# Attention in a Flamingo block: V as the stationary side in two column halves, exponentials per head, stages reordered

## The chip, the core and the metric

The kernel runs on one core of a Trainium2 chip. Its engines work side by side and meet through semaphores: TensorE (PE, matrix products and transposes into PSUM), VectorE (DVE), ScalarE (ACT), GpSimd (POOL) and SyncE (SP, which issues transfers). The metric is the device time of one execution in microseconds; lower is better.

## The reference

Two blocks follow one another on x, 8 sequences of 256 rows of 256 numbers. The first block aligns a context to x by dynamic time warping and adds a quantised feed-forward. The second is what the change touches:

```python
x = x + jnp.tanh(g_xattn[1]) * _L1_xattn_ref(_layernorm(x, axis=-1), ctx_1024, ...)
x = x + jnp.tanh(g_ffn[1]) * _L1_ffn_ref(_layernorm(x, axis=-1), ...)

# _L1_xattn_ref: 12 heads of 64, tab_x is the context of 77 rows
kv_in = layernorm(tab_x, tab_g, tab_b)
q = layernorm(layernorm(x, vid_g, vid_b) @ Wq, q_g, q_b)
k = layernorm(kv_in @ Wk, k_g, k_b)
v = kv_in @ Wv
q, k, v = (split(q) * scale, split(k), split(v))
attn = jax.nn.softmax(jnp.einsum('bhid,bhjd->bhij', q, k), axis=-1)
out = jnp.einsum('bhij,bhjd->bhid', attn, v)
return out.transpose(0, 2, 1, 3).reshape(...) @ Wo + bo
```

`_L1_ffn_ref` sends each row to the best two of eight experts; the logits of that choice are computed within the attention stage. All numbers are float32.

## The kernel before

The kernel has five stages: align, ffn, attention, route and experts. x stays on the chip as 16 tiles of 128 rows. `align` has prepared the keys and V for all eight sequences (`m.kT`, `m.v`; V of a head has 64 columns and a 65th of ones).

In `attention` each tile goes through a chain of short steps, each on one engine:

- `stats` (DVE), `rstd` (POOL), `norm` (DVE), `turn_x` (PE), `copy_x` (ACT): normalise x and transpose it.
- `query` (PE): 128 x 768 in banks 2 and 3. `query_stats`, `rstd_q`, `query_norm`: its norm. `turn_q`, `copy_q`: transposed in six blocks.
- `scores` (PE): 12 heads x 77 in banks 0 and 1, two heads in one product, with a block-diagonal copy of the keys that POOL prepares (`next_keys`).
- `shift` (DVE): the maximum of each head, and the difference, for all heads in one instruction each. `exponent` (ACT): one exponential of 924 columns.
- `turn_p(0)`, `turn_p(1)` with `copy_p`: the weights of six heads each transposed to 77 x 128 (`pT`).
- `values(0)`, `values(1)` (PE): pT of a head is stationary, V with its column of ones moves (65 columns), so the result has a row per row of x, and the sum of the weights in the 65th column. `average` (DVE) divides by it.
- `turn_o`, `copy_o`: the result transposed in six blocks. `output` (PE), in bank 2; `add_out` and `add_x` (DVE): bias and residual.
- `stats_y`, `rstd_y`, `norm_y`, `turn_y`, `copy_y`, `logits`, `keep_logits`: the norm of the sum, and the eight logits.

The order of the work on each engine is written out by `pipeline`: it takes a list of (stage, lag) and in turn k issues the stages in the order of the list, each for tile k - lag. Each stage begins with its waits on semaphores that count the tiles done. An engine works through its list strictly, so a waiting stage holds up all that follow it in the list. A PSUM bank that two stages share shows as a wait: query of a tile waits until what last stood in banks 2 and 3 has been read.

Of the kernel before, what the change touches and what calls it, by code (L numbers as in the profile page):

```python
# [1052 lines left out]
def attention(nc, ctx, m, a):  # L1053
# [10 lines left out]
    qn, qT, prob, o, oT = pair(INNER), pair(INNER), pair(HEADS * S), pair(INNER), pair(INNER)  # L1064
# [16 lines left out]
    stq, mvq, rq, top, rden = pair(12), pair(2), pair(1), arena.take(P, HEADS), arena.take(P, HEADS)  # L1081
# [10 lines left out]
    names = ("st mv v r t1 h xT hT k0 q stq mvq vq rq qg qn qT qTc kb S top sub exp PT PTc PV rden o oT oTc out o1 x3 "  # L1092
# [6 lines left out]
    q_ps = m.bank(2, 2)[:, :, 0:HALF]  # L1099
    t_ps = m.bank(4, 2)[:, :, 0:HALF]  # L1100
    p_ps = m.bank(6, 2)[:, :, 0:HALF]
    PVW = DH + 1

    pv_ps = [m.bank(3)[:, 0, 0:6 * PVW].rearrange("p (h e) -> p h e", h=6),
             m.bank(2)[:, 0, 0:6 * PVW].rearrange("p (h e) -> p h e", h=6)]

# [9 lines left out]
    with nc.Block() as block:  # L1116
# [23 lines left out]
        def _(pool):  # L1140
# [42 lines left out]
            pipeline(pool, [(rstd, 0), (rstd_q, 2), (next_keys, 3), (rstd_y, 5)], TILES, HEAD)  # L1183

        @block.scalar
        def _(act):
# [30 lines left out]
            def copy_y(t, p):  # L1217

                wait(q["yp"], t + 1)
                wait(q["xT"], cap(t + 6))  # L1220
# [3 lines left out]
            pipeline(act, [(copy_x, 2), (copy_q, 3), (copy_y, 7), (copy_p(0), 4), (copy_o, 5), (copy_p(1), 4),  # L1224
                           (exponent, 3)], TILES, HEAD)

        @block.tensor
        def _(pe):
# [13 lines left out]
            def turn_y(t, p):  # L1242
# [3 lines left out]
                wait(q["PTc"], cap(t + 3) * 2)  # L1246
# [5 lines left out]
            def logits(t, p):  # L1252

                if isinstance(t, int) and t == 0:
                    wait(q["ldg"], 64)
                wait(q["yT"], t + 1)
                wait(q["qg"], cap(t + 6))
                wait(q["o"], cap(t + 3) * 2)
                wait(q["lg"], t)
                for k in range(KD):  # L1260
                    mm = pe.matmul(m.bank(2)[:, 0, D:D + NE], yT[p][:, k * P:(k + 1) * P], wg[:, k, :],
                                   start=(k == 0), stop=(k == KD - 1))
# [13 lines left out]
            def turn_q(t, p):  # L1276
                wait(q["qn"], t + 1)

                if isinstance(t, int):
                    wait(q["qTc"], t)  # L1280
                wait(q["oTc"], t - 2)
# [17 lines left out]
            def turn_p(n):  # L1299
                def stage(t, p):  # L1300
                    wait(q["exp"], t + 1)
                    if not n:
                        wait(q["hT"], cap(t + 3))
                        wait(q["yT"], t - 2)
# [8 lines left out]
            def turn_o(t, p):  # L1313
                wait(q["o"], t * 2 + 2)
                wait(q["qTc"], cap(t + 3))
                for i in range(PAIRS):
                    mm = pe.transpose(t_ps[:, i // 3, i % 3 * P:(i % 3 + 1) * P], o[p][:, i * P:(i + 1) * P],
                                      m.ident)
                mm.then_inc(q["oT"], 1)

            def output(t, p):
                wait(q["oTc"], t + 1)
                wait(q["qg"], cap(t + 4))
                for i in range(PAIRS):
# [4 lines left out]
            def values(n):  # L1329
                def stage(t, p):  # L1330
                    b = (t - p) // 2
                    wait(q["PTc"], t * 2 + n + 1)
                    wait(q["qg"], cap(t + 3))
                    if n:
                        wait(q["o1"], t)
                        wait(q["lg"], t - 2)
                    for i in range(6):
                        mm = pe.matmul(pv_ps[n][:, i, :], pT[:, 6 * n + i, :],  # L1338
                                       m.v[:, bass.ds(b, 1), 6 * n + i, :].rearrange("s b e -> s (b e)"),
                                       start=True, stop=True)  # L1340
                    mm.then_inc(q["PV"], 1)
                return stage

            pipeline(pe, [(turn_y, 7), (turn_x, 2), (turn_q, 3), (query, 2), (turn_p(0), 4), (turn_o, 5), (scores, 3),
                          (turn_p(1), 4), (logits, 7), (output, 5), (values(0), 4), (values(1), 4)],
                     TILES, HEAD)

        @block.vector
        def _(dve):
# [40 lines left out]
            def shift(t, p):  # L1390

                s4 = s_ps.rearrange("p n (h s) -> p n h s", s=S)
                wait(q["S"], t + 1)
                wait(q["sub"], t)
                dve.tensor_reduce(top.rearrange("p (n h) -> p n h", n=2), s4, AX.X, ALU.max).then_inc(q["top"], 1)
                wait(q["top"], t + 1)
                wait(q["PT"], t * 2 - 2)
                dve.tensor_tensor(prob[p].rearrange("p (n h s) -> p n h s", n=2, s=S), s4,
                                  top.rearrange("p (n h) -> p n h", n=2).unsqueeze(3)
                                  .to_broadcast([P, 2, 6, S]), ALU.subtract).then_inc(q["sub"], 1)  # L1400

            def average(t, p):

                for n in range(2):
                    wait(q["PV"], t * 2 + n + 1)
                    wait(q["o"], t * 2 + n - 1)
                    dve.reciprocal(rden[:, 6 * n:6 * n + 6], pv_ps[n][:, :, DH]).then_inc(q["rden"], 1)
                    wait(q["rden"], t * 2 + n + 1)
                    wait(q["oT"], t - 1)
                    dve.tensor_tensor(o[p].rearrange("p (n h e) -> p n h e", n=2, e=DH)[:, n],  # L1410
                                      pv_ps[n][:, :, 0:DH],
                                      rden[:, 6 * n:6 * n + 6].unsqueeze(2).to_broadcast([P, 6, DH]),
                                      ALU.mult).then_inc(q["o"], 1)
# [26 lines left out]
            def keep_logits(t, p):  # L1440

                if isinstance(t, int) and t == 0:
                    wait(q["ldg"], 64)
                wait(q["G"], t + 1)
                wait(q["out"], cap(t + 3))
                dve.tensor_tensor(tile(m.logit, t), m.bank(2)[:, 0, D:D + NE], bg, ALU.add).then_inc(q["lg"], 1)

            pipeline(dve, [(stats, 0), (norm_y, 6), (norm, 1), (query_stats, 2), (shift, 3), (query_norm, 2),
                           (add_out, 5), (keep_logits, 7), (average, 4), (add_x, 5), (stats_y, 5)], TILES, HEAD)
# [458 lines left out]
```

## Time and profile before

| | |
|---|---|
| time, median of three executions | 910.47 us (910.48, 910.47, 901.83) |
| time of the profiled execution | 910.46 us |
| its span, first to last instruction | 908.5 us |
| PE, DVE, ACT busy in the span | 685.6, 562.9, 298.4 us |
| attention's work on PE | from 333.0 to 567.1 us |

Busy time is summed over the instructions of an engine, so it says how much of the span is worked, not what the end waits for. That is seen from a stretch in which the work repeats: in the attention stage one turn of all lists is one tile.

### The profile page before, as it was taken

What the parts mean: (1) busy time and instruction counts of PE and PEld (TensorE: products, weight loads), DVE (VectorE), ACT (ScalarE), POOL (GpSimd) and SP (SyncE); (2) the same over time, 40 slices, a digit from 0 to 9 for tenths busy, and PEclk for the clock granted to TensorE, in tenths of its full rate; (3) what the DMA queues carried; (4) which work ended last, traced back from release to release, by engine and by line L of the source; (5) the groups of instructions that cost most, each with busy time, mean ns of one, the idle gap of its engine ahead of it and who ended that gap; (6) DMA issues with size and microseconds to landing.
All of it is one profiled execution on the core that took longest, in us unless ns stands there. A gap on an engine that the chain in (4) does not pass through costs nothing. (4 is left out here: it accounts for less than half of the span.)

```text
span 908.5 us, 14198 instructions
## 1 busy us (share of the span) xinstructions
PE 685.6 (75%) x4144; PEld 568.0 (63%) x4151; DVE 562.9 (62%) x1464; ACT 298.4 (33%) x512; POOL 265.1 (29%) x443
## 2 busy tenths in 40 slices
PE   4815970455555447999999997059999999999993
PEld 3713530123232225889888986049999999999992
DVE  4568899799999836777777753914333333333331
ACT  5484972277777622333333332000000000000000
POOL 5300240133332022211222111313444444444431
PEclk9999995556766557999999998569999999999997
DMA  8213110300000010000000001946666656666544
GB/s 295 60 27 116 31 17 0 123 0 1 0 1 1 1 48 1 13 24 14 24 24 24 13 24 42 334 146 189 192 187 170 178 174 178 190 191 185 178 117 110
DMA packets 47352, 82.71 MB, mean 91 GB/s; under 512 B 10739, under 2 KB 34091, under 8 KB 46987
## 3 DMA queue, kind: packets, MB, share of 16 engines
q1 hardware_dynamic: 38627, 69.86, 24.0%
q0 software_dynamic: 7488, 10.23, 5.4%
q10 hardware_dynamic: 1184, 1.98, 0.6%
q8 instruction: 26, 0.43, 0.2%
q14 instruction: 27, 0.22, 0.1%
HBM read 69.45 MB, written 13.01 MB: 91 GB/s over the span
## 5 line engine op out<-in xcount | busy, mean ns | idle before, releaser
L1812 PEld LDWEIGHTS banks<-arena,early 128*128 128x128 f32 x1248 | 147.5, 194 | 3.6 <-issue 1.7
L1812 PE MATMUL banks<-arena,early 128*128 128x128 f32 x1248 | 147.9, 277 | 1.1 <-ACT arena L1786 1.1
L1823 PE MATMUL banks<-late,arena 128*128 x624 | 141.0, 379 | 0.0
L1823 PEld LDWEIGHTS banks<-late,arena 128*128 128x128 f32 x624 | 115.6, 190 | 14.2
L1845 DVE TENSOR_TENSOR arena<-banks,arena 128x1024 f32<-128x1024 f32 x39 | 47.8, 1225 | 111.8 <-PE banks L1812 111.8
L1786 ACT ACTIVATE arena<-banks 128x256 f32<-128x256 f32 x39 | 15.0, 384 | 291.0 <-PE banks L1802 291.0
L1774 POOL DMA_INDIRECT sum_dram<-arena x39 | 62.1, 1593 | 29.2 <-POOL arena L1772 29.2
L1853 DVE TENSOR_TENSOR arena<-banks,keep 128x256 f32<-128x256 f32 x39 | 16.6, 425 | 70.8 <-PE banks L1823 70.8
L1272 PE MATMUL banks<-late,arena 128*128 128x384 f32 x128 | 50.4, 542 | 1.2 <-DVE arena L1410 0.6
L916 PE MATMUL banks<-keep,arena 128*128 128x128 bf16 x128 | 16.1, 305 | 45.8 <-ACT arena L872 45.8
L1765 POOL DMA_INDIRECT arena<-y_dram,arena x39 | 40.2, 1032 | 27.7 <-POOL arena L1763 27.7
L575 PE MATMUL banks<-late,arena 128*77 128x384 f32 x128 | 47.0, 525 | 1.3 <-ACT arena L448 1.3
L1325 PE MATMUL banks<-late,arena 128*128 128x256 f32 x192 | 46.9, 395 | 0.6 <-ACT arena L1215 0.6
L1338 PEld LDWEIGHTS banks<-late,arena 77*128 77x128 f32 x384 | 45.3, 192 | 0.8
L1208 ACT ACTIVATE arena<-banks 77x768 f32<-77x768 f32 x32 | 25.8, 807 | 59.1 <-PE banks L1308 59.1
L1338 PE MATMUL banks<-late,arena 77*128 77x65 f32 x384 | 44.6, 273 | 0.0
L916 PEld LDWEIGHTS banks<-keep,arena 128*128 128x128 bf16 x128 | 12.0, 138 | 50.0 <-ACT arena L872 50.0
L1763 POOL COPY arena<-arena 128x1 uint32 (+1 forms) x39 | 34.1, 875 | 25.5 <-PE banks L1802 14.1
L1176 POOL TENSOR_SCALAR keep<-keep 128x1 f32<-128x1 f32 x16 | 3.5, 219 | 127.6 <-DVE keep L1431 92.1
L1325 PEld LDWEIGHTS banks<-late,arena 128*128 128x128 f32 x192 | 36.4, 197 | 5.2 <-ACT arena L1215 0.6
L711 DVE SCALAR_TENSOR_TENSOR early<-keep,arena,early 8x256 f32<-8x256 f32 x76 | 36.0, 474 | 2.9
L1272 PEld LDWEIGHTS banks<-late,arena 128*128 128x128 f32 x128 | 25.7, 212 | 18.0 <-issue 4.2
(281 smaller groups left out, 1371.2 us busy)
## 6 DMA issues: line engine op xcount, KB each, us to landing
early<-in_L_ffn_W_dram SPq DMA_DIRECT2D x39, 1024.0 KB, 5.1
late<-in_L_ffn_W_dram SPq DMA_DIRECT2D x8, 1024.0 KB, 11.8
sum_dram<-keep SPq DMA_DIRECT2D x17, 128.0 KB, 1.7
keep<-in_x_dram SPq DMA_DIRECT2D x4, 512.0 KB, 9.3
arena<-in_L_ffn_w_dram SPq DMA_DIRECT2D x2, 1024.0 KB, 11.9
y_dram<-keep SPq DMA_DIRECT2D x16, 128.0 KB, 1.7
out_dram<-sum_dram SPq DMA_DIRECT2D x4, 512.0 KB, 5.7
early<-early SPq DMA_DIRECT2D x35, 38.0 KB
```

Source lines behind the costliest of these rows:

```text
L575: mm = pe.matmul(m.bank(bank + n)[0:S, 0, 0:INNER // 2], kvT[b % 2][:, k, :], w[:, k, n * INNER // 2:(n + 1) * INNER // 2], start=(k == 0) ...
L711: dve.scalar_tensor_tensor(hopjunk, m.iota[0:B, :], path[:, i + 1:i + 2], djump_b[:, SEGS - 1 - i // 16, i % 16, :], ALU.is_le, ALU.mult, ...
L916: mm = pe.transpose(m.bank(6)[:, 0, k * 64:(k + 1) * 64].bitcast(BF16), zq[p][:, k * P:(k + 1) * P], m.identb)
L1272: mm = pe.matmul(q_ps[:, n, :], hT[:, k * P:(k + 1) * P], wq[:, k, n * HALF:(n + 1) * HALF], start=(k == 0), stop=(k == KD - 1))
L1325: mm = pe.matmul(m.bank(2)[:, 0, 0:D], oT[p][:, i * P:(i + 1) * P], wo[:, i, :], start=(i == 0), stop=(i == PAIRS - 1))
L1338: mm = pe.matmul(pv_ps[n][:, i, :], pT[:, 6 * n + i, :], m.v[:, bass.ds(b, 1), 6 * n + i, :].rearrange("s b e -> s (b e)"), start=True, st ...
L1763: pool.tensor_copy(col[p], m.token[:, bass.ds(s, 1)]).then_inc(q["col"], 1)
L1765: pool.indirect_dma_start(xs[p], None, m.y_dram, bass.IndirectOffsetOnAxis(ap=col[p], axis=0))\
L1774: pool.indirect_dma_start(m.sum_dram, bass.IndirectOffsetOnAxis(ap=dest[p], axis=0), result[p], None, compute_op=ALU.add).then_inc(added[p ...
L1812: mm = pe.matmul(h_ps[p][:, j, :], w1[p][:, k, j * P:(j + 1) * P], xT[p][:, k * P:(k + 1) * P], start=(k == 0), stop=(k == KD - 1))
L1823: mm = pe.matmul(y_ps[p], hT[p][:, k * P:(k + 1) * P], w2[:, bass.ds(of[2], 1), k, :].rearrange("p e d -> p (e d)"), start=(k == 0), stop= ...
L1845: dve.tensor_tensor(hT[p].rearrange("p (k j) -> p k j", k=HT), h_ps[p], b1.to_broadcast([P, HT, P]), ALU.add).then_inc(q["b"], 1)
```

## The change

V becomes the stationary side. A head's product is then V (77 x 64) against pT (77 x 128), and its result is already transposed: 64 partitions for the head's columns, 128 columns for the rows of x. Even heads write partitions 0-63, odd heads partitions 64-127, of the banks in which turn_o stood; turn_o, the copy `o` and `average` are gone, and the twelve heads are one group. The weights are divided by their sum before they are turned (`normalise`, on DVE, in two halves), and the sum comes from ACT: `exponent` is one instruction per head, reads the scores from PSUM, has minus the maximum as its bias and adds up its row; it stands in the list as eight heads and four heads. The logits move from bank 2 to the free columns of bank 0 beside the scores, one turn later. `output` stands between turn_p(1) and turn_y. All lists have a new order, and x is turned one turn earlier.

```diff
-    names = ("... kb S top sub exp PT PTc PV rden o oT oTc out o1 x3 "
+    names = ("... kb S ntop exp rden pn PT PTc oT oTc out o1 x3 "
...
+    lg_ps = m.bank(0)[:, 0, HEADS // 2 * S:HEADS // 2 * S + NE]
...
-    pv_ps = [m.bank(3)[:, 0, 0:6 * PVW].rearrange("p (h e) -> p h e", h=6),
-             m.bank(2)[:, 0, 0:6 * PVW].rearrange("p (h e) -> p h e", h=6)]
...
-            pipeline(pool, [(rstd, 0), (rstd_q, 2), (next_keys, 3), (rstd_y, 5)], TILES, HEAD)
+            pipeline(pool, [(rstd_q, 2), (next_keys, 3), (rstd, 0), (rstd_y, 5)], TILES, HEAD)
...
-            def exponent(t, p):
-                wait(q["sub"], t + 1)
-                act.activation(prob[p], prob[p], ACT.Exp).then_inc(q["exp"], 1)
+            def exponent(first, end):
+                def stage(t, p):
+
+                    wait(q["ntop"], t + 1)
+                    wait(q["PT"], t * 2 - 2)
+                    wait(q["rden"], t * 2 - 2)
+                    for j in range(first, end):
+                        act.activation(prob[p][:, j * S:(j + 1) * S], s_ps[:, j // 6, j % 6 * S:(j % 6 + 1) * S],
+                                       ACT.Exp, bias=ntop[:, j:j + 1], accum_out=den[p][:, j:j + 1])\
+                           .then_inc(q["exp"], 1)
+                return stage
...
-                    wait(q["PV"], t * 2 - 1 + n)
+                    wait(q["oT"], t)
...
             def query(t, p):
                 wait(q["hT"], t + 1)
-                if isinstance(t, int):
-                    wait(q["qg"], t)
-                wait(q["o"], t * 2 - 4)
+                wait(q["qg"], t)
+                wait(q["o1"], t - 3)
...
             def scores(t, p):
-                b = (t - p) // 2
+                b = t // 2
                 wait(q["qTc"], t + 1)
                 wait(q["kb"], b * 2 + 2)
-                wait(q["sub"], t)
+                wait(q["exp"], t * HEADS)
...
             def turn_p(n):
                 def stage(t, p):
-                    wait(q["exp"], t + 1)
+                    wait(q["pn"], t * 2 + n + 1)
...
-            def turn_o(t, p):
...
+            def values(t, p):
+
+                wait(q["PTc"], t * 2 + 2)
+                wait(q["qTc"], cap(t + 2))
+                wait(q["oTc"], t)
+                for j in range(HEADS):
+                    rows = slice(j % 2 * DH, (j % 2 + 1) * DH)
+                    mm = pe.matmul(t_ps[rows, j // 6, j % 6 // 2 * P:(j % 6 // 2 + 1) * P], m.v[:, t // 2, j, 0:DH],
+                                   pT[:, j, :], start=True, stop=True)
                 mm.then_inc(q["oT"], 1)
...
-            def values(n):
...
-            pipeline(pe, [(turn_y, 7), (turn_x, 2), (turn_q, 3), (query, 2), (turn_p(0), 4), (turn_o, 5), (scores, 3),
-                          (turn_p(1), 4), (logits, 7), (output, 5), (values(0), 4), (values(1), 4)],
-                     TILES, HEAD)
+            pipeline(pe, [(query, 2), (turn_q, 3), (turn_p(0), 4), (logits, 8), (scores, 3), (turn_p(1), 4),
+                          (output, 5), (turn_y, 7), (turn_x, 1), (values, 4)], TILES, HEAD)
...
-            def shift(t, p):
...
+            def tops(t, p):
+
                 wait(q["S"], t + 1)
-                wait(q["sub"], t)
...
+                wait(q["exp"], t * HEADS)
+                dve.tensor_reduce(ntop.rearrange("p (n h) -> p n h", n=2), s_ps.rearrange("p n (h s) -> p n h s", s=S),
+                                  AX.X, ALU.max, negate=True).then_inc(q["ntop"], 1)
+
+            def normalise(n):
+                def stage(t, p):
+
+                    heads = slice(6 * n, 6 * n + 6)
+                    wait(q["exp"], t * HEADS + 6 * n + 6)
+                    wait(q["pn"], t * 2 + n - 3)
+                    dve.reciprocal(rden[p][:, heads], den[p][:, heads]).then_inc(q["rden"], 1)
                     wait(q["rden"], t * 2 + n + 1)
...
+                    w = prob[p].rearrange("p (h s) -> p h s", s=S)[:, heads]
+                    dve.tensor_tensor(w, w, rden[p][:, heads].unsqueeze(2).to_broadcast([P, 6, S]), ALU.mult)\
+                       .then_inc(q["pn"], 1)
+                return stage
```

One full turn of PE's list before (L1248 turn_y, L1239 turn_x, L1283 turn_q, L1272 query, L1308 turn_p, L1317 turn_o, L1294 scores, L1261 logits, L1325 output, L1338 values):

```order
L1248 MATMUL banks<-keep 128x128 x2
L1239 MATMUL banks<-keep,arena 128x128 x2
L1283 MATMUL banks<-keep,arena 128x128 x6
L1272 MATMUL banks<-late,arena 128x384 x4
L1308 MATMUL banks<-keep,arena 77x128 x6
L1317 MATMUL banks<-keep,arena 128x128 x6
L1294 MATMUL banks<-arena 128x154 x6
L1308 MATMUL banks<-keep,arena 77x128 x6
L1261 MATMUL banks<-keep 128x8 x2
L1325 MATMUL banks<-late,arena 128x256 x6
L1338 MATMUL banks<-late,arena 128x65 x12
```

And the same turn of PE's list now (L1274 query, L1283 turn_q, L1308 turn_p, L1264 logits, L1294 scores, L1329 output, L1252 turn_y, L1243 turn_x, L1320 values):

```order
L1274 MATMUL banks<-late,arena 128x384 x4
L1283 MATMUL banks<-keep,arena 128x128 x6
L1308 MATMUL banks<-keep,arena 77x128 x6
L1264 MATMUL banks<-keep 128x8 x2
L1294 MATMUL banks<-arena 128x154 x6
L1308 MATMUL banks<-keep,arena 77x128 x6
L1329 MATMUL banks<-late,arena 128x256 x6
L1252 MATMUL banks<-keep 128x128 x2
L1243 MATMUL banks<-keep,arena 128x128 x2
L1320 MATMUL banks<-arena,late 64x128 x12
```

The six turnings of turn_o are gone, values has 64 x 128 results in place of 128 x 65, and output stands ahead of turn_y and turn_x instead of ahead of values.

A turn of ACT's list before (L1192 copy_x, L1197 copy_q, L1222 copy_y, L1208 copy_p, L1215 copy_o, L1201 the exponential):

```order
L1192 ACTIVATE arena<-banks 128x256
L1197 ACTIVATE arena<-banks 128x768
L1222 ACTIVATE keep<-banks 128x256
L1208 ACTIVATE arena<-banks 77x768
L1215 ACTIVATE arena<-banks 128x768
L1208 ACTIVATE arena<-banks 77x768
L1201 ACTIVATE arena<-arena 128x924
```

And now (L1193 copy_q, L1212 copy_p, L1202 the exponentials, L1188 copy_x, L1226 copy_y, L1219 copy_o):

```order
L1193 ACTIVATE arena<-banks 128x768
L1212 ACTIVATE arena<-banks 77x768 x2
L1202 ACTIVATE arena<-banks,arena 128x77 x8
L1188 ACTIVATE arena<-banks 128x256
L1226 ACTIVATE keep<-banks 128x256
L1219 ACTIVATE arena<-banks 128x768
L1202 ACTIVATE arena<-banks,arena 128x77 x4
```

The exponentials are twelve instructions, eight behind the two copies of pT and four behind copy_o.

A turn of DVE's list now, from norm_y on (L1420 norm_y, L1347 and L1350 stats, L1391 and L1394 normalise(0), L1401 add_out, L1405 add_x):

```order
L1420 TENSOR_SCALAR keep<-keep 128x256
L1347 BN_STATS arena<-keep 128x6
L1350 BN_AGGR arena<-arena 128x2
L1391 RECIPROCAL arena<-arena 128x6
L1394 TENSOR_TENSOR arena<-arena 128x462
L1401 TENSOR_TENSOR keep<-banks,late 128x256
L1405 SCALAR_TENSOR_TENSOR keep<-keep 128x256
```

add_out, which stood right behind query_norm, now stands behind normalise(0).

## Rows read from the trace of the kernel before

**Rows 1.** The page, part 1: engine, busy us, share of the span, instructions.
```profile
PE 685.6 (75%) x4144; PEld 568.0 (63%) x4151; DVE 562.9 (62%) x1464; ACT 298.4 (33%) x512; POOL 265.1 (29%) x443
```

**Rows 2.** Busy time by stretch: bounds, length, each engine's us (instructions), PEclk, DMA.
```profile
450.00:463.00 13.00, 13.00 (x91) 11.51 (x90) 10.12 (x22) 4.76 (x7) 2.88 (x7) 1.00 0.06 21
541.00:554.00 13.00, 11.99 (x88) 11.06 (x88) 4.92 (x15) 3.67 (x5) 0.78 (x2) 1.00 0.07 22
```

**Rows 3.** The timeline of PE over one full turn: start, length, line, tiles, shape, count.
```profile
442.53 0.39 PE L1248 MATMUL banks<-keep 128*128 128x128 f32 x2
...
443.67 2.82 PE L1272 MATMUL banks<-late,arena 128*128 128x384 f32 x8
446.32 0.82 PE L1308 MATMUL banks<-keep,arena 128*77 128x128 f32 x6
446.98 0.82 PE L1317 MATMUL banks<-keep,arena 128*128 128x128 f32 x6
447.63 1.74 PE L1294 MATMUL banks<-arena 128*128 128x154 f32 x12
449.21 0.82 PE L1308 MATMUL banks<-keep,arena 128*77 128x128 f32 x6
449.86 0.51 PE L1261 MATMUL banks<-keep 128*128 128x8 f32 x4
450.23 2.84 PE L1325 MATMUL banks<-late,arena 128*128 128x256 f32 x12
452.90 2.79 PE L1338 MATMUL banks<-late,arena 77*128 77x65 f32 x24
455.53 0.39 PE L1248 MATMUL banks<-keep 128*128 128x128 f32 x2
```

**Rows 4.** Groups by line on PE: busy us, mean ns of one, idle before.
```profile
L1308 PE MATMUL banks<-keep,arena 128*77 128x128 f32 x192 | 26.3, 273 | 2.4 <-ACT keep L1222 2.1 <-ACT arena L1208 0.3
```

**Rows 5.** Groups by line on ACT, attention's copies and its exponential.
```profile
L1208 ACT ACTIVATE arena<-banks 77x768 f32<-77x768 f32 x32 | 25.8, 807 | 59.1 <-PE banks L1308 59.1
L1201 ACT ACTIVATE arena<-arena 128x924 f32<-128x924 f32 x16 | 15.6, 976 | 18.4 <-DVE arena L1398 18.4
L1192 ACT ACTIVATE arena<-banks 128x256 f32<-128x256 f32 x16 | 6.1, 384 | 56.6 <-PE banks L1239 56.6
```

**Rows 6.** The timeline of ACT, two earlier stages with per-partition operands and sums.
```profile
95.54 1.93 ACT L425 ACTIVATE late<-banks,arena 128x77 f32<-128x77 f32 x6
...
263.96 1.15 ACT L863 ACTIVATE late<-arena 128x1024 bf16<-128x1024 f32 x1 [1.28 <-POOL arena L821]
265.02 0.19 ACT L863 ACTIVATION_READ_ACCUMULATOR late<-arena 128x1 f32 x1
265.11 0.58 ACT L840 ACTIVATE arena<-arena 128x256 f32<-128x256 f32 x1
```

**Rows 7.** Groups by line on ACT: the mean of one such small activation.
```profile
L425 ACT ACTIVATE late<-banks,arena 128x77 f32<-128x77 f32 x48 | 15.7, 448 | 1.1 <-PE banks L558 1.1
```

**Rows 8.** Groups by line on DVE in attention.
```profile
L1398 DVE TENSOR_TENSOR arena<-banks,arena 128x924 f32<-128x924 f32 x16 | 17.9, 1121 | 0.5
L1395 DVE TENSOR_REDUCE arena<-banks 128x12 f32<-128x924 f32 x16 | 17.9, 1120 | 5.7 <-PE banks L1294 5.7
...
L1410 DVE TENSOR_TENSOR arena<-banks,arena 128x384 f32<-128x384 f32 x32 | 17.8, 557 | 1.1
...
L1418 DVE TENSOR_TENSOR keep<-banks,late 128x256 f32<-128x256 f32 x16 | 6.8, 425 | 14.2 <-PE banks L1325 14.1
...
L1407 DVE RECIPROCAL arena<-banks 128x6 f32<-128x6 f32 x32 | 6.3, 195 | 20.3 <-PE banks L1338 20.3
```

**Rows 9.** The timeline of PE: the fourth query, the sixteenth, and the last logits.
```profile
366.56 2.82 PE L1272 MATMUL banks<-late,arena 128*128 128x384 f32 x8 [0.61 <-DVE arena L1410]
...
521.66 2.82 PE L1272 MATMUL banks<-late,arena 128*128 128x384 f32 x8
...
566.03 1.02 PE L1261 MATMUL banks<-keep 128*128 128x8 f32 x4 [0.47 <-ACT keep L1222]
```

More of the change, by code:

```diff
@@ L1063, in attention @@
     h, hT = arena.take(P, D), arena.take(P, D)
-    qn, qT, prob, o, oT = pair(INNER), pair(INNER), pair(HEADS * S), pair(INNER), pair(INNER)
+    qn, qT, prob, oT = pair(INNER), pair(INNER), pair(HEADS * S), pair(INNER)
     pT = arena.take(S, HEADS * P).rearrange("s (h j) -> s h j", h=HEADS)
@@ L1080, in attention @@
     m.y_dram = nc.dram_tensor("y_dram", [TILES * P, D], F32, kind="Internal").ap()
-    stq, mvq, rq, top, rden = pair(12), pair(2), pair(1), arena.take(P, HEADS), arena.take(P, HEADS)
+    stq, mvq, rq, ntop, den, rden = pair(12), pair(2), pair(1), arena.take(P, HEADS), pair(HEADS), pair(HEADS)
     wq = m.wa.rearrange("p (k n) -> p k n", k=KD)
@@ L1085, in attention @@
     HEAD = TILES
-    names = ("st mv v r t1 h xT hT k0 q stq mvq vq rq qg qn qT qTc kb S top sub exp PT PTc PV rden o oT oTc out o1 x3 "
+    names = ("st mv v r t1 h xT hT k0 q stq mvq vq rq qg qn qT qTc kb S ntop exp rden pn PT PTc oT oTc out o1 x3 "
              "qscale ldg sty mvy vy ry y yp yT G lg st_x").split()
@@ L1219, in copy_y @@
                 wait(q["yp"], t + 1)
-                wait(q["xT"], cap(t + 6))
+                wait(q["xT"], cap(t + 7))
                 wait(q["G"], t - 1)
                 act.activation(yT[p], m.bank(6)[:, 0, D:2 * D], ACT.Copy).then_inc(q["yT"], 1)
-            pipeline(act, [(copy_x, 2), (copy_q, 3), (copy_y, 7), (copy_p(0), 4), (copy_o, 5), (copy_p(1), 4),
-                           (exponent, 3)], TILES, HEAD)
+            pipeline(act, [(copy_q, 3), (copy_p(0), 4), (copy_p(1), 4), (exponent(0, 8), 3), (copy_x, 1),
+                           (copy_y, 7), (copy_o, 4), (exponent(8, HEADS), 3)], TILES, HEAD)
         @block.tensor
@@ L1245, in turn_y @@
                 wait(q["yT"], t)
-                wait(q["PTc"], cap(t + 3) * 2)
+                wait(q["PTc"], cap(t + 4) * 2)
                 for k in range(KD):
@@ L1252, in logits @@
             def logits(t, p):
-                if isinstance(t, int) and t == 0:
+                if t == 0:
                     wait(q["ldg"], 64)
                 wait(q["yT"], t + 1)
-                wait(q["qg"], cap(t + 6))
-                wait(q["o"], cap(t + 3) * 2)
+                wait(q["exp"], cap(t + 5) * HEADS)
                 wait(q["lg"], t)
                 for k in range(KD):
-                    mm = pe.matmul(m.bank(2)[:, 0, D:D + NE], yT[p][:, k * P:(k + 1) * P], wg[:, k, :],
+                    mm = pe.matmul(lg_ps, yT[p][:, k * P:(k + 1) * P], wg[:, k, :],
                                    start=(k == 0), stop=(k == KD - 1))
@@ L1277, in turn_q @@
                 wait(q["qn"], t + 1)
-                if isinstance(t, int):
-                    wait(q["qTc"], t)
-                wait(q["oTc"], t - 2)
+                wait(q["qTc"], t)
+                wait(q["oTc"], t - 1)
                 for i in range(PAIRS):
@@ L1300, in stage @@
                 def stage(t, p):
-                    wait(q["exp"], t + 1)
+                    wait(q["pn"], t * 2 + n + 1)
                     if not n:
                         wait(q["hT"], cap(t + 3))
-                        wait(q["yT"], t - 2)
+                        wait(q["yT"], t - 3)
                     wait(q["PTc"], t * 2 + n)
@@ L1311, in turn_p @@
                 return stage
-            def turn_o(t, p):
[L1314 to L1318, printed above, removed]
+            def values(t, p):
[6 more added lines that the diff above has]
+                                   pT[:, j, :], start=True, stop=True)
                 mm.then_inc(q["oT"], 1)
@@ L1323, in output @@
                 wait(q["qg"], cap(t + 4))
+                wait(q["o1"], t)
                 for i in range(PAIRS):
@@ L1327, in output @@
                 mm.then_inc(q["out"], 1)
-            def values(n):
[L1330 to L1342, printed above, removed]
-            pipeline(pe, [(turn_y, 7), (turn_x, 2), (turn_q, 3), (query, 2), (turn_p(0), 4), (turn_o, 5), (scores, 3),
-                          (turn_p(1), 4), (logits, 7), (output, 5), (values(0), 4), (values(1), 4)],
-                     TILES, HEAD)
+            pipeline(pe, [(query, 2), (turn_q, 3), (turn_p(0), 4), (logits, 8), (scores, 3), (turn_p(1), 4),
+                          (output, 5), (turn_y, 7), (turn_x, 1), (values, 4)], TILES, HEAD)
         @block.vector
@@ L1444, in keep_logits @@
                 wait(q["G"], t + 1)
[L1445 to L1449, printed above, removed]
+                wait(q["S"], cap(t + 6))
+                dve.tensor_tensor(tile(m.logit, t), lg_ps, bg, ALU.add).then_inc(q["lg"], 1)
+            pipeline(dve, [(norm, 1), (normalise(1), 4), (query_stats, 2), (keep_logits, 8), (tops, 3), (query_norm, 2),
+                           (norm_y, 6), (stats, 0), (normalise(0), 3), (add_out, 5), (add_x, 5), (stats_y, 5)],
+                     TILES, HEAD)
 def route(nc, ctx, m, a):
```

18 lines of the change are left out of this document (removed).

## The prediction

> **What bounds the kernel now.** I read the busy shares first, then the same shares by stretch, then the timeline of the stretch that the change touches. Over the whole program TensorE (PE) works 75% of the 908.5 us span [rows 1], but that mean hides the attention stage: in the stretch from 450 to 463 us PE is busy for 13.00 of 13.00 us at a granted clock of 1.00, while VectorE (DVE) has 10.12 and ScalarE (ACT) 4.76 [rows 2]. There every microsecond of PE work is a microsecond of time. The timeline of one turn gives the bill [rows 3]: from one turn_y (442.53) to the next (455.53) are 13.00 us, without a gap, and the starts divide them: ten turnings at the head (turn_y, turn_x, turn_q) 1.14, query 2.65, turn_p(0) 0.66, turn_o 0.65, scores 1.58, turn_p(1) 0.65, logits 0.37, output 2.67, values 2.63.
>
> The fourth query starts at 366.56 and the sixteenth at 521.66 [rows 9]: twelve turns in 155.1 us. The last logits end at 567.05, so a tail of 45.4 us follows; PE is busy 11.99 of 13.0 us in its middle [rows 2]. The rest of the program has no edit.
>
> **PE's part.** turn_o goes: 0.65 us a turn. values keeps twelve products of two passes each (24 passes), but V is now the stationary side, 64 columns wide, pT moves with 128 columns, and heads alternate between partitions 0-63 and 64-127 of the output. What else is in the turn costs as before: 13.00 - 0.65 - 2.63 = 9.72 us.
>
> The new values group has no row. Its bounds come from the nearest one, the turnings at L1308: 77 stationary columns, 128 moving ones, six in 0.82 us of which the last takes 0.273 [rows 3, 4], so a pass starts (0.82 - 0.273) / 5 = 0.109 us after the one before. One after another, 24 passes are 2.62 us. If a pass in one column half runs beside a pass in the other, it is 12 x 0.109 = 1.31. The row that is nearest speaks for the upper end, as its passes follow one another; but they all use the same stationary columns. What the rows do show is that a pass doesn't wait for its predecessor to finish (0.109 against 0.273), only for what both need; neighbours of different halves have their own stationary columns, moving data and output partitions. So I take the lower end, as somewhat likelier than not, and keep the upper one as a rival. That gives a PE turn of 9.72 + 1.31 = 11.03 us.
>
> The Trainium skill ("TensorEngine Tiling (Array Packing)", Key Properties) says that different tiles of the array can load weights and multiply in parallel; by it the group is 1.31 us; no run here shows it yet. The same section speaks against the change: a switch of tiling mode, which the kernel now makes twice a turn, drains the engine.
>
> If the change of tile makes the next pass wait for the last one's result, rows price it: 0.273 - 0.109 = 0.164 us, twice a turn 0.33, so PE's turn lies between 11.03 and 11.36.
>
> **ACT's part.** The one exponential of 924 columns (0.976 us, [rows 5]) becomes twelve of 77 columns that read the scores in PSUM, take -max as a per-partition operand and sum their row. ACT's rows give the price of such a head, e. An activation with a per-partition operand and a sum over 1024 columns starts at 263.96, its read of the sum at 265.02, the next instruction at 265.11 [rows 6]. A column costs (807 - 384) / 512 = 0.826 ns [rows 5], so 947 fewer leave 1.06 - 0.78 = 0.28 us, and with 0.09 for the read e = 0.37. From the other side, six activations of 77 columns with two such operands take 1.93 us, the last 0.448 [rows 6, 7]: a step of 0.296, with the read 0.39. I take 0.38. Bounds: 0.30 (the read costs nothing) and 0.64 (0.448 and 0.19 end to end). ACT's own work grows from 4.76 to 4.76 - 0.98 + 12 x 0.38 = 8.3 us a turn, under PE's 11.03.
>
> **DVE's part.** The subtraction goes (1.12), the two scalings by 1/sum [rows 8] grow from 384 to 462 columns, 0.557 to about 0.64 by the slope to the 924 columns. 10.12 - 1.12 + 0.17 = 9.2 us a turn, hidden under PE. The maxima are as before. POOL (2.88 us a turn) and the stores on SP only change their place in the turn.
>
> **The new waits.** Two loops now run through ACT, and both have to fit into a turn. The first: query writes the bank in which output stood, so it waits for add_out of the turn before; on DVE add_out stands behind normalise(0), which waits for six exponentials of that turn, which on ACT stand behind the second copy of pT, which waits for turn_p(1). From query's start: 2.65 + 0.66 + 0.66 + 0.37 + 1.58 + 0.65 = 6.57 to the end of turn_p(1) [rows 3], 0.16 for the last result, copy 0.81 [rows 5], 6e, reciprocal 0.20, product 0.64, add_out 0.43 [rows 8]; with about 0.2 for the wake-ups (an estimate) 9.0 + 6e. With e = 0.38 that is 11.3 us. PE is queued behind this wait with everything.
>
> The second: scores has one buffer, so it waits for all twelve exponentials of the tile before. copy_q 0.81, scores 1.58, turn_p(1) 0.65, last result 0.16, copy 0.81, 8e, copy_x and copy_y 0.77, copy_o 0.81, 4e, wake-ups 0.3: 5.9 + 12e, 10.5 us at e = 0.38. It passes 13.0 at e = 0.59.
>
> So PE (11.03 to 11.36) and the first loop (11.3) come out level; I take a turn of **11.3 us**.
>
> **The sum.** Twelve turns: 12 x 11.3 = 135.6 against 155.1, -19.5. The tail holds three more values groups and four more turn_o, at most 3 x 1.32 + 4 x 0.65 = 6.6; its later turns wait for chains and not for PE, so I take -4. The fill: the first tiles wait for twelve exponentials (4.6) where they waited for 1.12 + 0.98, but turn_x comes a turn earlier; between 0 and +2.5, I take +1.5. Logits are a turn later, at the end of the tail where nothing stands between, so nothing. Together -22. The profiled execution took 910.46 us, which is the median of the three (910.48, 910.47, 901.83): **888 us**.
>
> **Rivals.**
> 1. *The halves don't overlap* (the change then saves only turn_o). 9.72 + 2.62 = 12.34 to 12.67 with the switches; at 12.5, twelve turns are 150.0, -5.1; the tail -1.3, the fill +1.5: 905.5 us. For it: no row shows two passes at a time; and where passes are short of columns (65 in values now, [rows 3]: 24 in 2.79, so 0.109 each) they get no faster. Against: those load 128 stationary columns each.
> 2. *A head costs a little more*, e about 0.47, by semaphores or the read. The first loop is then 9.0 + 2.8 = 11.8 us, twelve turns 141.6, -13.5; tail -3, fill +2: 896 us. PE would have idle time at every query.
> 3. *ACT becomes the bound, slower than before.* If the read of the sum can't overlap, e = 0.64, and the second loop is 5.9 + 7.7 = 13.6 us: twelve turns 163.2, +8.1; the first two full turns of the fill are 12 x 0.26 = 3.1 longer each, which with the +1.5 is +7.5; tail -1.5: 924 us. It decides from e = 0.59 on. Against it: the two rows of ACT that come nearest both show overlap.
>
> **Chances.** Forecast 0.50, rival 1 0.26, rival 2 0.12, rival 3 0.09, what I don't see 0.03. One per cent (9.1 us) is about what can be told from no change. Forecast and rival 2 lie below 901.4, rival 1 within 1%, rival 3 above: faster 0.63, same 0.26, slower 0.11. The range: with e = 0.30 and no switch cost the turn is 11.03 (-3.2) and the tail may give all of its 6.6 (-2.6), 882; the three times of before lie 8.7 us apart without any edit, of which I allow half: 878. Upwards it takes in rival 1 with its full switch cost (12 x 0.17 = 2 more): 907. Rival 3 is left out.
>
> **What would show it.** Right: the 24 passes of values in about 1.4 to 1.6 us, started in pairs; queries 11.3 us apart; ACT's heads 0.37 to 0.39 apart; a short idle time of PE before query, released by DVE's add_out. Passes of values 0.109 apart are rival 1; heads over 0.45 apart rival 2; PE waiting before scores for the exponentials in every turn rival 3. A granted clock under 1.00 in the full turns would make all of this wrong: PE had 92% busy at 1.00 in the tail [rows 2], and the forecast has 97%.

## The result and the profile after

The changed kernel takes **883.71 us** (median of 4 runs, 875.1 to 884.05) where the kernel before took 906.23 in the same comparison (4 runs, 901.83 to 910.48): ratio 0.973, 95% interval 0.968 to 0.979. The forecast was 888. The profiled execution took 883.50 us with a span of 881.6.

First the busy shares of the page and two stretches of the new kernel (columns as in [rows 1, 2]; the first stretch lies in the full turns, the second in the tail).

```profile
PE 659.0 (75%) x4054; PEld 534.1 (61%) x4055; DVE 547.5 (62%) x1448; ACT 339.3 (38%) x880; POOL 266.0 (30%) x443
```

```profile
443.00:455.00 12.00, 12.00 (x87) 10.06 (x87) 9.60 (x22) 8.00 (x36) 3.82 (x9) 1.00 0.08 25
515.00:527.00 12.00, 10.36 (x83) 9.29 (x82) 5.86 (x15) 7.92 (x33) 0.79 (x3) 0.96 0.07 23
```

PE's total falls by 26.6 us (685.6 - 659.0) and the span by 26.9. In the full turns PE is still busy for all of the time at a granted clock of 1.00: the bound has not moved, it has become smaller. The exponentials show as ACT's load: 8.00 of 12 us, where it had 4.76 of 13.

Now PE's timeline over one turn, and the later ones' queries and last logits (start, length, line, tiles, shape, count, and in brackets the idle time before with its releaser).

```profile
366.64 2.85 PE L1274 MATMUL banks<-late,arena 128*128 128x384 f32 x8 [0.73 <-ACT arena L1188]
...
434.13 2.85 PE L1274 MATMUL banks<-late,arena 128*128 128x384 f32 x8
436.82 0.82 PE L1283 MATMUL banks<-keep,arena 128*128 128x128 f32 x6
437.47 0.82 PE L1308 MATMUL banks<-keep,arena 128*77 128x128 f32 x6
438.13 0.51 PE L1264 MATMUL banks<-keep 128*128 128x8 f32 x4
438.54 1.84 PE L1294 MATMUL banks<-arena 128*128 128x154 f32 x12
440.22 0.82 PE L1308 MATMUL banks<-keep,arena 128*77 128x128 f32 x6
440.87 2.76 PE L1329 MATMUL banks<-late,arena 128*128 128x256 f32 x12
443.46 0.38 PE L1252 MATMUL banks<-keep 128*128 128x128 f32 x2
443.68 0.38 PE L1243 MATMUL banks<-keep,arena 128*128 128x128 f32 x2
443.99 1.53 PE L1320 MATMUL banks<-arena,late 77*64 77x128 f32 x24
445.45 2.85 PE L1274 MATMUL banks<-late,arena 128*128 128x384 f32 x8
...
502.06 2.85 PE L1274 MATMUL banks<-late,arena 128*128 128x384 f32 x8
...
540.73 1.02 PE L1264 MATMUL banks<-keep 128*128 128x8 f32 x4 [0.47 <-ACT keep L1226]
```

From one query (434.13) to the next (445.45) are **11.32 us**, without a bracket in between: PE waits for nothing. Against [rows 3], the line of turn_o is gone (0.65), and the 24 passes of values take 443.99 to 445.45 = 1.46 where they took 2.63. The stages of attention, from such rows and from [rows 9]:

| stretch | before | after | difference | predicted |
|---|---|---|---|---|
| first to fourth query | 32.46 | 32.28 | -0.2 | +1.5 |
| fourth to sixteenth query (12 turns) | 155.10 | 135.42 | -19.7 | -19.5 |
| sixteenth query to the end of the last logits | 45.38 | 39.69 | -5.7 | -4 |
| all other stages | 675.6 | 674.2 | -1.3 | 0 |

Executions of one kernel, the kernel before included, differ by up to 17 us, much of it in stages that carry no edit: attention begins at 333 to 334 us in most profiles and at 324.5 in one below (output last), where the first stage's distance products took 1.01 us a group of eight instead of 1.83. Medians and ranges below are over all executions of a kernel, while the ratios and their 95% intervals leave out those more than 1.5% above its fastest. Since a difference of a few microseconds in the times can be chance, stretches of attention are compared from the traces.

### The profile page after: what moved, and what is told of

Read it like the earlier page. It is cut to its first block and busy times, and to the rows that moved or that the text cites. A ratio compares the mean times of both kernels' runs of the same rounds, so it can differ in the third digit from the quotient of the medians.

```text
span 881.6 us, 14285 instructions
## 1 busy us (share of the span) xinstructions
PE 659.0 (75%) x4054; PEld 534.1 (61%) x4055; DVE 547.5 (62%) x1448; ACT 339.3 (38%) x880; POOL 266.0 (30%) x443
## 5 line engine op out<-in xcount | busy, mean ns | idle before, releaser
L1202 ACT ACTIVATE arena<-banks,arena 128x77 f32<-128x77 f32 x192 | 58.9, 328 | 1.8 <-DVE arena L1382 1.8
L1274 PE MATMUL banks<-late,arena 128*128 128x384 f32 x128 | 51.7, 552 | 7.4 <-ACT arena L1188 5.1
L1329 PE MATMUL banks<-late,arena 128*128 128x256 f32 x192 | 45.3, 387 | 0.4 <-ACT arena L1219 0.4
L1747 POOL COPY arena<-arena 128x1 uint32 (+1 forms) x39 | 35.0, 898 | 23.6 <-PE banks L1786 13.1
L1274 PEld LDWEIGHTS banks<-late,arena 128*128 128x128 f32 x128 | 25.8, 213 | 26.1 <-issue 9.7
L1202 ACT ACTIVATION_READ_ACCUMULATOR arena<-banks,arena 128x1 f32 x192 | 40.6, 212 | 0.0
L1329 PEld LDWEIGHTS banks<-late,arena 128*128 128x128 f32 x192 | 36.1, 195 | 4.9 <-ACT arena L1219 0.5
L1212 ACT ACTIVATE arena<-banks 77x768 f32<-77x768 f32 x32 | 25.7, 802 | 30.2 <-PE banks L1308 30.2
L1756 POOL COPY arena<-arena 128x1 uint32 (+1 forms) x39 | 7.1, 182 | 100.0 <-DMA sum_dram<-arena 82.5
```

Source lines behind the costliest of these rows:

```text
L1202: act.activation(prob[p][:, j * S:(j + 1) * S], s_ps[:, j // 6, j % 6 * S:(j % 6 + 1) * S], ACT.Exp, bias=ntop[:, j:j + 1], accum_out=den[ ...
L1274: mm = pe.matmul(q_ps[:, n, :], hT[:, k * P:(k + 1) * P], wq[:, k, n * HALF:(n + 1) * HALF], start=(k == 0), stop=(k == KD - 1))
L1329: mm = pe.matmul(m.bank(2)[:, 0, 0:D], oT[p][:, i * P:(i + 1) * P], wo[:, i, :], start=(i == 0), stop=(i == PAIRS - 1))
L1747: pool.tensor_copy(col[p], m.token[:, bass.ds(s, 1)]).then_inc(q["col"], 1)
```

## The experiments

My theory: PE's own sum sets the turn, and it is smaller because two passes of values run at a time, one in each column half. Rivals: the halves give nothing and the rest does it; or a loop through ACT sets the turn, or nearly so.

### All heads in one column half

All twelve products write partitions 0 to 63.

```diff
-                    rows = slice(j % 2 * DH, (j % 2 + 1) * DH)
+                    rows = slice(0, DH)
```

> Odd heads write the same 64 partitions as even heads (so half of the attention's result is lost); 24 passes of 64 stationary columns stay. Theory (the gain of values is that two passes run side by side in two column halves): the passes follow one another at 0.109, values 2.62 + switches instead of 1.46, a turn 12.6 instead of 11.32, twelve turns +15.7, tail +3.5: about 903 us. Rival (the shorter load of 64 stationary columns makes the group quick): no change, turn 11.3, 884 us.

899.16 us (889.32 to 903.67), ratio to the kernel before 0.981 (0.976 to 0.987). PE's timeline of one turn of it, in part:

```profile
439.65 0.38 PE L1243 MATMUL banks<-keep,arena 128*128 128x128 f32 x2
439.97 2.83 PE L1320 MATMUL banks<-arena,late 77*64 77x128 f32 x24
442.73 2.85 PE L1274 MATMUL banks<-late,arena 128*128 128x384 f32 x8
445.42 0.82 PE L1283 MATMUL banks<-keep,arena 128*128 128x128 f32 x6
...
455.36 2.85 PE L1274 MATMUL banks<-late,arena 128*128 128x384 f32 x8
```

The same 24 passes now take 439.97 to 442.73 = 2.76 us, and the turn 455.36 - 442.73 = 12.63. So the overlap of the halves is worth 2.76 - 1.46 = 1.30 us a turn, and twelve turns are 151.06 against 135.42. A narrow window at the start of the group shows the pairs. First the changed kernel, then this one:

```profile
432.67 0.33 PE L1320 MATMUL banks<-arena,late 77*64 77x128 f32 x2
```

```profile
439.97 0.32 PE L1320 MATMUL banks<-arena,late 77*64 77x128 f32 x1
```

Within 0.09 us the changed kernel has started two passes (x2), which together last 0.33; the other has started one, which lasts 0.32. Two passes, one in each half, take the time of one.

### Even heads first, then the odd ones

```diff
-                for j in range(HEADS):
+                for j in (0, 2, 4, 6, 8, 10, 1, 3, 5, 7, 9, 11):
```

> The six even heads first, then the six odd ones; nothing else changes. Theory (only neighbours in the program run side by side, since PE starts its passes in order): one pair at the seam overlaps, values 2.5 + switches, a turn 12.5, about 901 us. Rival (PE brings passes of the two halves together itself): turn 11.3, 884 us.

897.04 us (886.15 to 897.63), ratio 0.983 (0.976 to 0.990). PE, the values group and the next query:

```profile
437.78 2.45 PE L1320 MATMUL banks<-arena,late 77*64 77x128 f32 x24
440.17 2.85 PE L1274 MATMUL banks<-late,arena 128*128 128x384 f32 x8
```

2.39 us, and a turn of 12.24: nearly as slow as with one half alone, though the same twelve products use both halves. Halves overlap only where their passes stand near one another in the program. Here that is the seam where the even passes meet the odd ones. A stretch of 0.3 us there, and one of the same length in the kernel with one half:

```profile
438.60 0.77 PE L1320 MATMUL banks<-arena,late 77*64 77x128 f32 x9
```

```profile
440.78 0.71 PE L1320 MATMUL banks<-arena,late 77*64 77x128 f32 x5
```

Nine passes run in the one stretch and five in the other: four odd passes run beside the last four even ones. The single starts in the trace form two series with steps of 0.109 us; the second begins at 438.71 and the last start of the first is at 439.03, so the first odd pass starts ahead of three even ones that stand before it in the program. This saves 2.76 - 2.39 = 0.37 us, where the one pair that I had assumed would save 0.11, and is why the turn lies 0.26 below the 12.5 of the theory. The reach is a few passes, and within it the expectation's "PE starts its passes in order" does not hold.

### The same products with 128 stationary columns

Each head loads 128 columns of V, of which 64 are its own, so no instruction of the turn has another tile size, and output rows of two heads overwrite each other.

```diff
-                    rows = slice(j % 2 * DH, (j % 2 + 1) * DH)
-                    mm = pe.matmul(t_ps[rows, j // 6, ...], m.v[:, t // 2, j, 0:DH],
-                                   pT[:, j, :], start=True, stop=True)
+                    at = min(j * (DH + 1), (HEADS - 2) * (DH + 1))
+                    mm = pe.matmul(t_ps[:, j // 6, ...],
+                                   m.v[:, t // 2].rearrange("s h e -> s (h e)")[:, at:at + P], pT[:, j, :],
+                                   start=True, stop=True)
```

> Each head has 128 stationary columns (its V and the columns behind it) and writes all 128 partitions, so PE's tile never changes; the attention's result is lost. 24 passes one after another. Theory (the switch of tile costs 0.24 us a turn): values 2.62, a turn 12.4, 0.2 to 0.3 shorter than with all heads in one half of 64: about 899 us. Rival (the 0.24 isn't the switch): the same turn as with all heads in one half.

897.68 us (896.07 to 901.25), ratio 0.988 (0.984 to 0.992). PE:

```profile
438.32 0.38 PE L1243 MATMUL banks<-keep,arena 128*128 128x128 f32 x2
438.54 2.84 PE L1320 MATMUL banks<-arena,late 77*128 77x128 f32 x24
441.22 2.75 PE L1274 MATMUL banks<-late,arena 128*128 128x384 f32 x8
443.81 0.82 PE L1283 MATMUL banks<-keep,arena 128*128 128x128 f32 x6
...
453.57 2.75 PE L1274 MATMUL banks<-late,arena 128*128 128x384 f32 x8
```

Turn_x to values takes 0.22 here and 0.32 with one column half; values 2.68 and 2.76; query 2.59 and 2.69. The three differences add up to 0.28 us, and the turns differ by as much (12.35 and 12.63). Between the passes of the group little changes: single ones start 0.112 us apart here and 0.109 there, 0.06 us over the group. The rest lies at the two borders, where this kernel lacks the change of tile. So the change, to and back, costs 0.28 us a turn net of that, or about 0.34 at the borders alone. That it is the tile, and not the 128 columns or partitions as such, no other run separates.

### Output last in the turn

```diff
-                          (output, 5), (turn_y, 7), (turn_x, 1), (values, 4)], TILES, HEAD)
+                          (turn_y, 7), (turn_x, 1), (values, 4), (output, 5)], TILES, HEAD)
```

> PE's list with output behind values, at the end of the turn, instead of between turn_p(1) and turn_y. Theory (query must wait for add_out, which frees bank 2, and output's place hides that): PE waits at each query for the last result 0.16, add_out 0.43 and the wake-ups, at least 0.7 us a turn and up to 1.8 where DVE's later stages are held up too; turn 12.0 to 13.1, 892 to 906 us. Rival (PE's sum of work alone sets the turn): 11.3, 884 us.

907.45 us (6 runs, 898.37 to 914.98), ratio 0.991 (0.987 to 0.995). The turn is 13.34, longer than either theory had, and attention 233.35, as long as before the change (232.95). PE:

```profile
427.16 0.82 PE L1308 MATMUL banks<-keep,arena 128*77 128x128 f32 x6
428.97 0.41 PE L1252 MATMUL banks<-keep 128*128 128x128 f32 x2 [0.99 <-ACT arena L1212]
...
430.99 2.86 PE L1329 MATMUL banks<-late,arena 128*128 128x256 f32 x12
434.45 2.82 PE L1274 MATMUL banks<-late,arena 128*128 128x384 f32 x8 [0.61 <-DVE keep L1401]
```

Two waits appear. Query waits for add_out (L1401), as expected: output and the wait take 3.46 us where output alone takes 2.59, +0.87. The other one I had not foreseen: turn_y, right behind turn_p(1), waits for copy_p (L1212) to empty the bank that it writes; 1.81 instead of 0.65, +1.16. Together the 2.0 us by which the turn is longer. In the changed kernel output's 2.6 us of PE work stand exactly over both.

### Six exponentials twice: the first six, or the last six

Each of six heads runs its exponential a second time into a spare tile: +6 activations a turn. Shown for the first six; the other kernel has `j >= 6`.

```diff
                     for j in range(first, end):
+                        if j < 6:
+                            act.activation(again[p][:, j % 6 * S:(j % 6 + 1) * S], s_ps[...],
+                                           ACT.Exp, bias=ntop[:, j:j + 1], accum_out=sums[p][:, j % 6:j % 6 + 1])
```

> Each of the first six heads' exponentials is done twice (the extra one into a spare place), six times 0.30 more for ACT in every turn. Theory (the first loop: query waits for add_out, which stands behind normalise(0), which waits for six heads): in the kernel after, add_out was done 0.4 us before query, so the turn grows by 1.8 - 0.4 to 12.7; twelve turns +16.5, with fill and tail about 903 us. Rival (ACT has 8.0 us of work in a turn of 11.32, so 1.8 more is hidden): turn 11.3, 884 us.

> The same extra work, but for the last six heads, which normalise(0) doesn't wait for. Theory (place decides, not ACT's sum; the second loop is 5.9 + 18 x 0.30 = 11.3): turn 11.3 to 11.5, fill and tail up to 4 more: 884 to 890 us. Rival (ACT's work as such sets the turn): as with the first six, 12.7 and 903 us.

The last six twice: 886.7 us (2 runs, 886.61 and 886.78), the turn 11.32 as without them, twelve turns 135.42; what it has above the changed kernel lies in fill and tail. The first six twice: 918.62 us (917.38 and 919.87), ratio 1.021 (1.009 to 1.033), twelve turns 163.03. Same work, other place. PE's queries in the slower one (L1278 there; L1405 is its add_out):

```profile
423.57 4.51 PE L1278 MATMUL banks<-late,arena 128*128 128x384 f32 x8 [1.42 <-DVE keep L1405]
438.01 2.82 PE L1278 MATMUL banks<-late,arena 128*128 128x384 f32 x8 [1.39 <-DVE keep L1405]
450.77 4.51 PE L1278 MATMUL banks<-late,arena 128*128 128x384 f32 x8 [1.39 <-DVE keep L1405]
```

Two stretches of it around two of these queries (columns as in [rows 2], PEclk the third from the end):

```profile
438.00:441.00 3.00, 2.99 (x12) 1.89 (x13) 2.74 (x8) 1.72 (x9) 1.15 (x2) 1.00 0.13 44
...
450.00:455.00 5.00, 4.23 (x8) 2.34 (x9) 3.32 (x9) 2.48 (x12) 1.15 (x2) 0.66 0.08 26
```

Every query now waits for add_out, the loop of the prediction, and the turns are 12.76 and 14.44 in alternation. The loop accounts for the 12.76: 9.0 + 12 heads x 0.30 = 12.6. The rest is TensorE's clock: with 1.39 us of idle time ahead of every query, every other query runs in part at the lower level, 1.2 GHz (4.51 against 2.82 us, and a granted clock of 0.66 over its stretch), which adds 1.69. That is 6 x 1.69 = 10 of the 15 us by which I missed; fill and tail are 3.1 and 3.4 longer than in the changed kernel. With output last, where each turn has waits of 0.99 and 0.61 us, every query of the full turns takes 2.82; no run shows what in the longer wait makes the difference.

### copy_q in two halves

The scores start 0.41 us after logits, and the first of them waits for copy_q. Here turn_q and copy_q signal each half of three pairs, and scores waits per half.

```diff
-                wait(q["qT"], t + 1)
-                wait(q["S"], t - 1)
-                act.activation(halves(qT[p]), t_ps, ACT.Copy).then_inc(q["qTc"], 1)
+                for n in range(2):
+                    wait(q["qT"], t * 2 + n + 1)
+                    wait(q["S"], t - 1)
+                    act.activation(halves(qT[p])[:, n], t_ps[:, n], ACT.Copy).then_inc(q["qTc"], 1)
...
+                    if i % 3 == 0:
+                        wait(q["qTc"], t * 2 + i // 3 + 1)
```

> copy_q in two instructions of 384 columns, the first after three of the six transposes, and scores waits for each half by itself. Theory (in the kernel after, scores take 1.68 instead of 1.58 because they wait for copy_q, which ends 0.06 before them): scores 1.58, a turn of 11.2, twelve turns -1.2 to -1.7: about 882 us where the kernel after has 883.7. Rival (the 0.10 is something in the bank or the switch): turn 11.32 as before, no change.

877.9 us (6 runs, 872.36 to 880.65), ratio 0.975 (0.968 to 0.982). PE:

```profile
434.88 0.51 PE L1265 MATMUL banks<-keep 128*128 128x8 f32 x4
435.24 1.82 PE L1297 MATMUL banks<-arena 128*128 128x154 f32 x12
436.90 0.82 PE L1311 MATMUL banks<-keep,arena 128*77 128x128 f32 x6
```

Logits to scores is 0.36 instead of 0.41, scores still 1.66 instead of the 1.58 of [rows 3]: their +0.1 is not a wait for copy_q. The full turn is 11.26, and the first three of the twelve are 10.59, 10.60 and 10.81 instead of 11.10, 11.11 and 11.32. These three have no logits yet. First turn_p(0) and the scores of such a turn in the changed kernel, then in this one:

```profile
381.08 0.82 PE L1308 MATMUL banks<-keep,arena 128*77 128x128 f32 x6
382.14 1.84 PE L1294 MATMUL banks<-arena 128*128 128x154 f32 x12 [0.24 <-ACT arena L1193]
```

```profile
379.04 0.82 PE L1311 MATMUL banks<-keep,arena 128*77 128x128 f32 x6
379.70 1.74 PE L1297 MATMUL banks<-arena 128*128 128x154 f32 x12
381.28 0.82 PE L1311 MATMUL banks<-keep,arena 128*77 128x128 f32 x6
```

Here the wait for copy_q (L1193) is real, and the halves remove it: turn_p(0) to scores is 0.66 instead of 1.06. And without logits ahead of them scores take 381.28 - 379.70 = 1.58 in this kernel, with logits 1.66. So most of the +0.1 comes with the logits. Whether by their 8 columns or by bank 0, which they share with the scores, is not shown.

To see whether this beats the changed kernel, both ran again side by side:

> The changed kernel as it is, beside the version with copy_q in halves, on one chip. Theory (the attention stage is 207.4 us, the rest moves by itself): attention 207 us again, 884 us or 10 less where the first stage is short. Rival (the ratio measured first is partly chance): a ratio to the kernel before nearer to 0.98.

> copy_q in two halves again. Theory (its gain is in the turns that a chain bounds, the first and the last, and 0.06 in a full turn): attention 202 us, 5 us less than the changed kernel, in the time 0.5% less. Rival (the 5.9 us of the first look were chance): attention above 206 us.

Changed kernel 883.09 us (6 runs, 877.18 to 883.98), ratio 0.980 (0.975 to 0.986), which is the rival's; with copy_q in halves **872.61** (865.32 to 880.53), ratio 0.967 (0.960 to 0.973). By the times it is the fastest of all kernels here, though its two slowest executions (880.21 and 880.53) lie among those of the changed kernel. Of the 10 us the traces show little, and both expectations on attention were missed: the changed kernel's is 202.1 us for 207, and the version with halves has 204.6 for 202. The 5 us between their first profiles (207.4 and 202.0) are thus no gain of the halves alone.

What does repeat is the twelve turns: 133.32 and 134.92 against 135.42 and 135.43, and the 134.92 holds one query at the lower clock (4.45 us for 2.85), 1.60 us without which it is 133.32 too. The tails are alike (37.7 and 37.8 against 37.8 in the changed kernel's second profile). The fill differs by more than the gain, and in either direction (28.89 in the changed kernel's second profile, 31.84 beside it), because its queries run at one clock or the other (the second query 2.82 us in the one, 4.51 in the other). So 0.06 us in each of nine turns and 1.5 us in the three ahead of them, 2.1 in all, are shown. The rest of the 10 us is open: only one execution of each was profiled, the fastest of the changed kernel and the slowest of the one with halves. An early first stage, as in the profile with output last, would account for nearly 10 us by itself.

## Why the prediction was right

**The bound.** PE is busy for all of the time in the full turns at a granted clock of 1.00, 13.00 of 13 us before and 12.00 of 12 after, so PE time taken out of a turn came out of the time. Right.

**values.** Predicted 1.31 us (the lower of two bounds), measured 1.46 with the change of tile in it; one column half gives 2.76. Rival 1 would have been the kernel with one half: 12.63 a turn (predicted 12.34 to 12.67) and 899 us. That lies within the range given for the time, 878 to 907, as do most kernels here, so it is the turn and not the time that decides between them. The reasoning from what a pass has to wait for held; what it left open is how near the passes of the two halves must stand. The Trainium skill ("TensorEngine Tiling (Array Packing)", Key Properties) says that tiles load and multiply in parallel: the trace agrees for neighbours (two passes in 0.33 us), and the runs limit it by order (2.39 us for the same products sorted by half).

**The change of tile.** Bounds 0 to 0.33 us a turn, measured 0.28 as the difference of two kernels; the changed kernel's own rows against [rows 3] give as much (0.31 for 0.22 ahead of values, the 0.15 by which 1.46 exceeds 1.31, and 2.69 for 2.65 in query). It is thus near the upper bound. The same section of the skill says that a change of tiling mode drains the engine; the two kernels that differ in it show a cost, 0.28, which agrees. That the next pass waits for the last result, as the bound had it, is not shown: by the profile's ends, which are modelled, turn_x (443.68, 0.38 long) is still running when values starts at 443.99.

**PE's sum.** 9.72 + 1.31 + 0.28 = 11.31; measured 11.32. That the two agree to 0.01 is luck, as errors of up to 0.1 cancel: scores take 1.68 instead of 1.58 and logits 0.41 instead of 0.37, output 2.59 instead of 2.67 and turn_q 0.65 instead of 0.70. Before, output came behind logits and now scores do; in both kernels the group that follows the 8-column passes, and shares their bank, takes about 0.1 longer.

**e, the cost of a head on ACT: the term that was mis-sized.** Predicted 0.38, bounds 0.30 to 0.64, measured 0.30. ACT and DVE between turn_p(1) and the next query:

```profile
430.45 0.31 ACT L1202 ACTIVATE arena<-banks,arena 128x77 f32<-128x77 f32 x1
430.66 0.20 ACT L1202 ACTIVATION_READ_ACCUMULATOR arena<-banks,arena 128x1 f32 x1
430.75 0.32 ACT L1202 ACTIVATE arena<-banks,arena 128x77 f32<-128x77 f32 x1
...
432.41 0.19 DVE L1391 RECIPROCAL arena<-arena 128x6 f32<-128x6 f32 x1 [0.21 <-ACT arena L1202]
432.63 0.67 DVE L1394 TENSOR_TENSOR arena<-arena 128x462 f32<-128x462 f32 x1
433.22 0.41 DVE L1401 TENSOR_TENSOR keep<-banks,late 128x256 f32<-128x256 f32 x1
...
434.13 0.59 PE L1274 MATMUL banks<-late,arena 128*128 128x384 f32 x1
```

The read of the sum starts 0.21 after its activation, not 0.28, and the next head 0.09 after that, as in [rows 6]. So 0.30 is the lower bound but not for its reason, that the read costs nothing: the activation ahead of the read is shorter than either estimate had it. Six heads are 1.8 us instead of 2.3, and add_out ends at 433.63 (433.22 + 0.41), half a microsecond before query starts.

**Which of the two sets the turn.** I called PE and the first loop level, at 11.3. PE alone is right: the loop is 9.0 + 1.8 = 10.8, and two of the signs that I named, idle time of PE before query and heads 0.37 to 0.39 apart, did not show. That the turn came out at 11.3 all the same is in part luck: I took the figure where the loop stood, half a microsecond too long, and PE's own sum reached it because the change of tile cost nearly its upper bound. That the loop is there, with its 9.0, the six exponentials done twice show: 12.76 where it says 12.6, and no change for six that lie outside it. Rivals 2 and 3 died by e = 0.30. What the prediction did not see is that output's place behind turn_p(1) covers two waits that cost 0.9 and 1.2 us.

**ACT and DVE.** 8.00 of 12 us is 7.5 in a turn of 11.32 (predicted 8.3, by e); 9.60 of 12 is 9.1 (predicted 9.2). The scaling takes 0.644 (predicted 0.64). Right: both hidden.

**Fill and tail.** Tail -5.7 for -4, fill -0.2 for +1.5. Neither can be settled to a microsecond, because the clock of single groups moves both. In the changed kernel's second profile the tail is 37.8 us, 1.9 shorter and so 7.6 below that of before, which is more than the 6.6 that I called the most. One output that runs at the lower clock in the profile of the result (a granted clock of 0.50 from 526 to 529 us) runs at the full one there. First the profile of the result, then the second one:

```profile
527.14 3.88 PE L1329 MATMUL banks<-late,arena 128*128 128x256 f32 x12
```

```profile
522.40 2.76 PE L1329 MATMUL banks<-late,arena 128*128 128x256 f32 x12
```

The tail before has such a slow output too (4.48 us). The fill lies between 28.9 and 35.4 in the profiles of these kernels, much of it by the clock of its queries. In the profile of the result both lean to the same side, and make up, with 1.3 in stages without an edit, nearly all of the 5 us between the forecast and the profiled execution (883.50).

## What to carry to other kernels

Two products with 64 output partitions each cost TensorE about one, if they are written alternately; sorted by half they cost nearly two. Count the change of tile once per group and put such products together. Ahead of the sum of a saturated engine, list what each of its groups covers: moving output by three places gave back all that the change had gained in attention, and six more activations a turn cost a full turn nothing in one place and 1.4 to 3.1 us in another. Where two profiles of one kernel differ by more than the gain, compare the turns that repeat, and see at which clock their groups ran.

## What was new about the hardware

- Passes of different column halves start together only if they stand near one another in the program: in turn 1.46 us for 24, sorted by half 2.39, one half alone 2.76. At the seam of the sorted order four pairs ran together, and a pass of the second half started ahead of three of the first that stood before it.
- A change between tiles of 128 and 64 stationary columns and back costs 0.28 us a turn.
- An activation of 77 columns with a sum takes 0.30 us of ACT in a row of them, of which the read of the sum is 0.09.
- With idle time of 1.39 us before each query, every other one ran in part at 1.2 GHz (4.51 for 2.82 us): in such turns a wait on a busy TensorE cost more than twice its own length. With waits of 0.99 and 0.61 us a turn none did.
